# ScalarE weighs and GpSimd adds the third block of states in every fourth gate slot

**Trace summary.** How to read it: one execution, slowest core, us unless ns; L and a number is a source line. 1 busy time by engine, 2 the same in 40 slices (tenths; PEclk the granted TensorE clock), 3 DMA queues, 4 the chain that set the end, 5 groups by cost and what they waited for, 6 DMA issues and landing times.

```text
span 2741.1 us, 41647 instructions
## 1 busy us (share of the span) xinstructions
PE 2650.1 (97%) x14980; PEld 1529.4 (56%) x14980; DVE 2393.4 (87%) x2900; ACT 1584.7 (58%) x2657; POOL 1999.0 (73%) x957
## 2 busy tenths in 40 slices
PE   6999999899999999999999999989999998999999
PEld 3545555355555555555555555556666665565644
DVE  5978887699999998888888888899999999999920
ACT  4445535666666667777777777755555555444500
POOL 2302223188899898989898988989899898999811
PEclk9999999999999999999999999999999998999999
DMA  7755476244555545454454546565654657666541
GB/s 247 236 177 192 143 261 212 102 164 149 179 174 179 182 129 160 128 157 135 140 153 139 155 124 171 177 187 133 164 145 134 166 132 242 180 180 186 157 126 58
DMA packets 338798, 449.10 MB, mean 164 GB/s; under 512 B 170592, under 2 KB 181088, under 8 KB 334496
## 3 DMA queue, kind: packets, MB, share of 16 engines
q1 hardware_dynamic: 338592, 446.43, 54.5%
HBM read 312.39 MB, written 133.96 MB: 163 GB/s over the span
## 4 chain that ended last, share of the span: by engine, by line
PE 36%; DVE 29%; issue 10%; POOL 2%; DMA 1%; SPq 1%; ACT 0%; DVEq 0%; POOLq 0%; ACTq 0%
DVE inj L1555 16%; DVE ysum L1575 9%; PE main_bank L1794 7%; PE main_bank L1796 7%; PE xtp_turned L1752 6%; PE main_bank L1870 4%; PE misc_bank L1796 4%; PE misc_bank L1794 4%; PE misc_bank L1870 2%; POOL inj L1699 1%; DVE work L1609 1%; DMA gs_s<-work 1%; PE main_bank L1805 1%; DVE us L1584 1%; DVE xa L1620 1%
## 5 line engine op out<-in xcount | busy, mean ns | idle before, releaser
L1699 POOL TENSOR_TENSOR inj<-dd,bb 128x2048 f32<-128x2048 f32 x255 | 1156.8, 4537 | 170.1 <-PE xtp_turned L1752 169.2
L1752 PE MATMUL xtp_turned<-ident,inj 128*128 128x128 f32 x4096 | 626.3, 276 | 39.8 <-DVE inj L1555 30.5
L1555 DVE TENSOR_TENSOR_SCAN inj<-ssm_decay,carry,inj 128x512 f32<-128x512 f32 x512 | 651.7, 1273 | 2.8 <-ACT ssm_decay L1405 2.2
L1555 DVE TENSOR_TENSOR_SCAN inj<-main_decay,carry,inj 128x512 f32<-128x512 f32 x512 | 648.3, 1266 | 1.5 <-ACT main_decay L1405 1.3
L1752 PEld LDWEIGHTS xtp_turned<-ident,inj 128*128 128x128 f32 x4096 | 504.1, 142 | 253.1 <-DVE inj L1555 79.1
L1575 DVE SCALAR_TENSOR_TENSOR ysum<-xtp_turned,cT,ysum 128x512 f32<-128x512 f32 x707 | 517.1, 732 | 94.8 <-PE xtp_turned L1752 94.0
L1405 ACT ACTIVATE main_decay<-dd,aneg 128x512 f32<-128x512 f32 x511 | 351.4, 688 | 386.4 <-DVE inj L1555 386.0
L1405 ACT ACTIVATE ssm_decay<-dd,aneg 128x512 f32<-128x512 f32 x511 | 352.5, 690 | 302.7 <-DVE inj L1555 301.6
L1794 PE MATMUL main_bank<-xx,work 128*128 128x512 f16 x936 | 354.8, 379 | 0.2 <-ACT work L1418 0.2
L1796 PE MATMUL main_bank<-xx,work 128*128 128x512 f16 x936 | 354.8, 379 | 0.0
L1712 POOL TENSOR_TENSOR ysum<-ysum,work 128x512 f32<-128x512 f32 x239 | 305.8, 1280 | 10.5 <-ACT work L1451 10.5
(11 more groups left out here) (210 smaller groups left out, 3953.1 us busy)
## 6 DMA issues: line engine op xcount, KB each, us to landing
bb<-bt_s SPq DMA_DIRECT2D x128, 512.0 KB, 6.0
work<-w_s SPq DMA_DIRECT2D x48, 512.0 KB, 3.9
work<-in_gu_q SPq DMA_DIRECT2D x88, 256.0 KB, 3.4
u_s<-inj SPq DMA_DIRECT2D x64, 256.0 KB, 4.4
dd<-dt_s SPq DMA_DIRECT2D x32, 512.0 KB, 7.6
gs_s<-work SPq DMA_DIRECT2D x64, 256.0 KB, 6.4
us<-u_s SPq DMA_DIRECT2D x60, 256.0 KB, 5.6
gs<-gs_s SPq DMA_DIRECT2D x60, 256.0 KB, 6.4
```

What stands on the lines that cost most here:

```text
L1555: v.tensor_tensor_scan(inj[:, s % RING, j, :], decay[j % 2][:, :], inj[:, s % RING, j, :], carry[:, step % G * J + j, n:n + 1], ALU.mult, ...
L1699: pool.tensor_tensor(inj[:, e % RING, :, :], dub[:, step % 2, :, :], bb[:, e % (2 * B_PAIRS):e % (2 * B_PAIRS) + 1, :].broadcast_to([P, J, ...
L1752: mm = pe.transpose(turned[t % 2][:, j * P:(j + 1) * P], inj[:, s % RING, j, t * P:(t + 1) * P], ident[:, :])
```

**Starting point.**

- median of 3 runs: 2741.14 us (2740.27 to 2741.88)
- the profiled execution: 2742.86 us
- its span in the trace: 2741.1 us
- granted TensorE clock, mean: 0.99 of 2.4 GHz
- busy over the span: PE 97%, DVE 87%, POOL 73%, ACT 58%
- chain that ended last: PE 36%, DVE 29%, issue 10%, POOL 2%, DMA 1%

**Reference program.**

```python
xn = _layernorm(x)
proj = xn @ W_in.T
x, gate = proj[..., :D_IN], proj[..., D_IN:]
x = silu(causal_conv(x, conv_w) + conv_b)
ts, Bm, Cm = rms-normed parts of x @ W_x.T
dt = softplus(ts @ W_dt.T + b_dt);  A = -exp(A_log)
def step(state, inp):                                  # scan over the tokens
    state = state * exp(dt_t[..., None] * A) + (dt_t * u_t)[..., None] * B_t[:, None, :]
    y = einsum('bdn,bn->bd', state, C_t)
y = (ys + x * D) * silu(gate)
s = y @ W_out.T
g = silu(ffn(xn))        # ffn: silu(gate) * up, then down; 4-bit weights plus low rank
out = x_in + s * g
```

**Patch.** In the gate slots 1, 5, 9, ..., 57 (15 of them) the third block of states (t = 2) is weighed by ACT and added by POOL; DVE's `add_up` of it, in slots 2, 6, ..., 58, is gone. Two waits of `weigh_third` change with it: the one on `d_bl`, which had protected the first use, is dropped, and the one on the last sum of this kind stands only where there was one four slots before. SP's list is the same.

```diff
             def third(s):
-                return DOWN0 <= s < DOWN0 + 4 * TT - 8 and s % 4 == 1
+                return (0 <= s < FF0 or DOWN0 <= s < DOWN0 + 4 * TT - 8) and s % 4 == 1
...
                     def weigh_third(s):
                         step, n = divmod(s, N)
                         act.wait_ge(s_turn, LEAD + s * TPC + ADDS)
-                        act.wait_ge(s_acc, LEAD + accs_before(s - 4) + 1)
-                        act.wait_ge(d_bl, LEAD + 1)
+                        if third(s - 4):
+                            act.wait_ge(s_acc, LEAD + accs_before(s - 4) + 1)
```

**After the run.** Run time went up by 0.9%.

The changed kernel takes 2766.14 us in the median (2765.36 to 2766.93, 4 runs), beside 2741.51 for the kernel before: 24.6 us or 0.90% more, ratio 1.009 with a 95% interval of 1.0073 to 1.0108. The forecast was 2764.3. The profiled execution is 2766.62 us with a span of 2764.8.

What follows compares the result with a forecast made beforehand. DVE was taken to bound the gate slots, PE close behind. Delays of 29.3 + 3.0 less 9.1 slack gave +23.2 us on 2742.86 profiled, 2766.1; the median, 1.7 lower, was 2764.3 us, range 2750 to 2775.

Steps and rivals of the forecast that it cites:

- What bounds the gate slots: Slots 26 to 29: DVE sets the pace, PE close behind; removing an add saves DVE 0.65 us per four slots.
- ACT: Gate slots: the new 0.67 us weighing ahead of the old one and an exp is hidden, with 0.3 us to spare.
- POOL's delay: POOL's add waits for ACT ahead of `inj` of slot s + 4, starting it 2.09 us later, 3.0 the first time.
- The store, its landing and DVE's need: 15 gate-tile stores behind the load of B: 107.2 us from store to need, landings 96.6, slack 0.61 us each.
- The gain cancels: Per four gate slots DVE gains 0.65 us but stalls that much longer, leaving the delay less the slack.
- The sum: Over the 15 gate-slot groups: delays 29.3 + 3.0 less slack 9.1, net +23.2 us.
- The rival that the store lands in time: Gate-slot stores land under 4.3 us, so no stall and 9.7 us gained: 2731.4 us; chance 0.09.
- The estimate of 2.6 us: Gate-tile store landing by the skill's fit, 2.0 us plus bytes over 436 GB/s; would leave some 4 us of slack.
- POOL saturating: Rival: POOL's backlog in gate slots passes between groups, delaying other `inj` and stores: +38 us, 2779; chance 0.03.

Runs made afterwards that it cites:

- hold_only: Kernel before plus the change's ACT weighing and POOL add on scratch data in 15 gate slots, DVE keeping all its adds; 2765.6 us, ratio 1.0082.
- store_first_before: Kernel before with SP issuing the gate-tile store ahead of the load of B in odd slots; 2738.7 us, ratio 0.9983.
- load_last_before: Kernel before with SP's load of B in odd slots moved behind the gate-tile store and the down-weights load; 2738.7 us, ratio 0.9992.
- store_first_after: Changed kernel with SP issuing the gate-tile store ahead of the load of B in odd slots; 2735.5 us, ratio 0.9975.
- hold_twice: Same as hold_only but with two scratch adds on POOL in each place instead of one; 2781.5 us, ratio 1.0143.
- dve_only: Kernel before without DVE's add of the third block in the 15 gate slots, nothing in its place on ACT or POOL; 2736.5 us, ratio 0.9978.
- pool_behind: Changed kernel with POOL's add of the third block moved from ahead of `inj` to just behind it in gate slots; 2739.8 us, ratio 0.9991.
- load_last_after: Changed kernel with SP's load of B in odd slots moved behind the gate-tile store and the down-weights load; 2730.3 us, ratio 0.9956.
- load_last_behind: Changed kernel with SP's load of B behind store and down-weights load, and POOL's add behind `inj`; 2729.9 us, ratio 0.9959.

**Why the prediction was right.**

- **What bounds the gate slots.** DVE, with PE close behind: slot 26 shrank by 0.66 us (0.65 was put), and PE didn't stop it. Right.
- **ACT.** The chain of exp, new weighing, old weighing, exp starts at 757.58 and its last exp at 759.35, which is 1.77 us; DVE's scans next to it stand without a gap. Hidden, as put, but for 0.1 us in slots 56 and 60.
- **POOL's delay.** Put at 2.09 us for `inj` of slot 29; measured 8.15 - 6.07 = 2.08. Over all 15 the mean is 2.24 instead of 2.15: three of them, ahead of the stalls in slots 4, 48 and 60, start 0.2 to 0.7 later than put. Worth 1.4 us in all.
- **The store, its landing and DVE's need.** The 15 landings with the 0.1 to DVE's start were put at 6.54 on average (6.44 + 0.1) and measured at 6.60. Worth 0.9 us. The spread from one store to the next (5.99 to 7.14) didn't matter, since there are 15.
- **The gain cancels.** hold_only shows it: the same whole time with and without the gain. Its stretch is 2.3 us shorter than the change's, of which its earlier `inj` and longer landings explain 1.2.
- **The sum.** 23.2 was put for all 15 groups. The first of the gains, in slot 2, lies ahead of the stretch of slots 4 to 60, so the stretch was put at 23.2 + 0.65; with 1.4 and 0.9 that is 26.2, and 25.9 was measured. The profiled execution came out 23.8 us slower, since the stretches outside gave back 2 us; that nearness to 23.2 is in part luck. The medians differ by 24.6.
- **The rival that the store lands in time** asked for landings under 4.3 us. None was. The estimate of 2.6 us, worked out from the Trainium skill, "DMA: Bandwidth & Descriptors", section "Anatomy of one DMA — SWDGE (gpsimd) path", did not hold here: the page's fit is for one DMA, on another path, and the median landing of such a store is 6.4 us in the change and 4.5 to 5.7 in the three kernels with the add that issue it ahead of the load of B. The quickest stores of store_first_before and load_last_before, issued with no other transfer directly before or behind them, landed after 2.4 us, which is near it.
- **POOL saturating** would have shown in waits for POOL by DVE; there are none, and POOL idles 34.9 us for ACT in this stretch.
- **What the prediction did not see** is the second transfer behind the same load of B, `in_dq`. In the change it is hidden by the stall that the store causes (ACT waits for it, DVE waits longer), so the time came out right without it. It made the forecast of the first repair wrong: slots 4 to 60 of store_first_after took 420.5 us, where 421.8 less the 9.2 of the removed adds would be 412.6.

**What to carry to other kernels.**

Price a wait by what stands behind it in program order, on every queue that it reaches: POOL's wait of 2 us was harmless for POOL's own product, and cost 26 us through a DMA list in which an urgent store stood behind a load that nobody needed yet. Where an engine is busy without a gap, that doesn't mean that its inputs have slack: compare, for each transfer it consumes, the time from issue to need with the landing time, before taking work off it. And where one repair brings less than the sum said, look for the next transfer in the same list.

**What the runs showed of the hardware that I had not expected.**

- A GpSimd add of a 128 x 512 tile to itself takes 1.04 us in all 45 instances of hold_only and hold_twice; an add of two different tiles takes 1.27 to 1.28 in the median (1.25 to 1.33 in the change).
- The landing of the same 256 KB store goes with its company in the queue. The median over 600 to 1000 us is 6.1 to 6.6 us in the six kernels in which the odd slots' store goes directly behind the load of B (before, the change, hold_only, hold_twice, dve_only, pool_behind), and 4.4 to 5.7 in the five that issue it ahead of the load (store_first_before 4.7, store_first_after 5.7, load_last_before 4.4, load_last_after 5.3, load_last_behind 4.5). The stores with no other DMA issued within 0.3 us before or behind them show it best: 3.7 us in the median of 24 in store_first_before, 3.0 in the median of 21 in load_last_before. What makes the five differ among themselves was not tried.
